# Moving the end of two attention stages into the stages behind them, in a four-stage kernel on one Trainium2 core

### What does this kernel compute?

```python
x = L0_attn_query                                   # (2, 1024, 128)
x = _layernorm(x + _L0_attn_ref(x, Wq, Wk, Wv, Wp, bp))   # 16 heads of 64
x = _layernorm(x + _L0_ffn_ref(x, ...))             # LN, 128 -> 512, silu, 512 -> 128, times 0.5
x = _layernorm(x + _L1_attn_ref(x, wq, wk, wv, wo)) # one head of 128
x = _layernorm(x + _L1_ffn_ref(x, ...))             # RMS norm, router, top 2 of 8 experts, one shared
```

### Which lines change?

- The last pair's output projection leaves `attend_heads`: `o_pair` and `wp_pair` become persistent, and `turn_o`, the copy, `times_wp` and the addition run in `quantised_ffn`, for both chunks with banks of their own, `times_wp` between the products of chunk 0.
- While the last pair of `attend_heads` runs, SP loads the feed-forward weights (8 DMAs behind its own last ones), DVE sums chunks 0 and 1, ACT takes their roots, DVE makes `h` for both and the weights, PE transposes the small rows and chunk 0 of `h`, ACT makes `h_turned` of chunk 0. Chunks 2 and 3 (the second batch) are summed and rooted in `quantised_ffn`.
- `attend_once`: within the last step only the output product, the addition and the sums of chunks 0 and 1 are left; their roots are taken once, after the step's exponentials, and `n_tok` is made between the value products. POOL takes over the normalisation of `X`. PE transposes chunk 0, and its `nt`, `nt_hi`, `nt_lo` are made in this block. Chunks 2 and 3 go to `mix_experts`.
- `mix_experts` begins with the output products of chunks 2 and 3; chunk 1 is transposed between them, 2 and 3 after chunks 0 and 1 of the shared expert. `route` moves behind chunk 1, `turn_gates` behind chunk 3, and POOL normalises `X` of chunks 2 and 3 after the shared expert.
- Many tiles now share one `arena`, which first holds the values `V` of the first attention; so the loads of the weights wait for the last `v_now`.

The core of the diff:

```diff
@@ attend_heads, sync: after the last step
+            def after():
+                for g in range(2):
+                    sp.wait_ge(v_in[g], 16 * PAIRS_ALL)
+                sp.dma_start(fq["q1"], a["L0_ffn_fc1_q"]).then_inc(fq["w_in"], 16)
+                sp.dma_start(fq["s1"], ...).then_inc(fq["w_in"], 16)
+                sp.dma_start(fq["q2"], ...).then_inc(fq["w_in"], 16)
+                sp.dma_start(fq["s2"], ...).then_inc(fq["w_in"], 16)
+                # and four small loads on rows_in
@@ tensor
             def after():
                 i = PAIRS_ALL
+                NF = fq["b1_rows"].shape[0]
+                pe.wait_ge(fq["rows_in"], 64)
+                pe.wait_ge(x_taken[1], x1_base(PAIRS_ALL - 1))
+                nc.tensor.transpose(bank_x[1][:, 0:NF], fq["b1_rows"][:], ident[0:NF, 0:NF])
+                nc.tensor.transpose(bank_x[1][:, NF:NF + 2], fq["affine_rows"][:], ident[0:2, 0:2]).then_inc(fq["cols_turned"], 1)
+                pe.wait_ge(fq["h_done"], 1)
+                for j in range(4):
+                    last = nc.tensor.transpose(bank_m[0][:, j * P:(j + 1) * P], fq["h"][:, 0, j, :], ident[:])
+                last.then_inc(fq["turned"], 1)
                 times_v(i - 1, 3, 0, 4 * UNITS)
-                for c in range(2):
-                    turn_o(i - 1, c, X0_END + 2 * c)
-                    times_wp(i - 1, c, X0_END + 2 * c + 1)
+                pe.wait_ge(wp_in, 32 * PAIRS_ALL)
@@ scalar
+                if last and s == 2:
+                    act.wait_ge(fq["eps_set"], 3)
+                    for b0 in range(2):
+                        root_of_input(nc, act, fq, b0)
@@ vector
+            def ffn_ahead(s, u):
+                if (s, u) == (2, 5):
+                    ...
+                    sums_of_input(nc, dve, X, fq, 0)
+                if (s, u) == (2, 6):
+                    sums_of_input(nc, dve, X, fq, 1)
+                if (s, u) == (3, 1):
+                    for g in range(2):
+                        dve.wait_ge(v_in[g], 16 * PAIRS_ALL)
+                if s == 3 and u in (1, 2):
+                    normalise_ffn(nc, dve, X, fq, u - 1)
+                if (s, u) == (3, 4):
+                    dve.wait_ge(fq["w_in"], 64)
+                    for w in "12":
+                        nc.vector.scalar_tensor_tensor(out=fq["w" + w], in0=fq["q" + w], scalar=-128.0, in1=fq["s" + w],
+                                                       op0=ALU.add, op1=ALU.mult).then_inc(fq[f"w{w}_ready"], 1)
@@ quantised_ffn, tensor
-            turn(0)
-            pe.wait_ge(w1_ready, 1)
+            for c in range(2):
+                turn_o(c)
             for c in range(CHUNKS):
                 first(c)                 # after products 0 and 1 of chunk 0: times_wp(0), times_wp(1)
@@ scalar
             for c in range(CHUNKS):
                 silu(c)
                 if c == 0:
+                    take_turned(1)
+                    for late in range(LATE, CHUNKS):
+                        root_of_input(nc, act, fq, late)
@@ vector
+            for c in range(2):
+                add_y(c)
+                sums_of_input(nc, dve, X, fq, LATE + c)
+            for c in range(2):
                 enter(c)
-                if c + 2 < CHUNKS:
-                    normalise(c + 2)
-                if c:
-                    leave(c - 1)
-                    finish(c - 1)
-            leave(CHUNKS - 1)
-            finish(CHUNKS - 1)
+            for c in range(LATE, CHUNKS):
+                normalise_ffn(nc, dve, X, fq, c)
+            leave(0)
+            finish(0)
+            enter(2)
+            enter(3)
+            for c in range(1, CHUNKS):
+                leave(c)
+                finish(c)
@@ attend_once
-        FINISH_AT = {(STEPS - 1, 0): 0, (STEPS - 1, 4): 1}
+        WO_AT = {(STEPS - 1, 0): 0, (STEPS - 1, 4): 1}
+            for c in range(EARLY):                       # gpsimd, at its end
+                normalise_input(nc, pool, X, ln, c)
+                    if step == STEPS and kt == TB - 3:   # tensor
+                        turn_tokens(0)
+                if step == STEPS - 1:                    # scalar, behind the step's last key tile
+                    act.wait_ge(eps_set, 2)
+                    for c in range(EARLY):
+                        root_of_variance(nc, act, ln, c, EPS_RMS)
-                    if (step, kt - 1) in FINISH_AT:      # vector
-                        finish(FINISH_AT[step, kt - 1])
-            for c in range(CK // 2, CK):
-                finish(c)
+                    if (step, kt - 1) in WO_AT:
+                        c = WO_AT[step, kt - 1]
+                        add_and_sum(nc, dve, X, ln, c, bank_m[c % 2])
+                    if step == STEPS and kt in (1, 3):
+                        normalise_tokens(nc, dve, X, persist["n_tok"], ln, kt // 2)
@@ mix_experts
-        GATES_AT = 2
+        ROUTE_AT, GATES_AT = 1, 3
+                if first_ffn:                            # gpsimd, behind its four chunks
+                    for c in range(LATE, CK):
+                        normalise_input(nc, pool, X, ln, c)
+            times_wo(LATE)                               # tensor
+            turn_tokens(1)
+            for c in range(LATE + 1, CK):
+                times_wo(c)
+            biases(0, 0)                                 # scalar
+            act.wait_ge(turned, 2)
+            nc.scalar.activation(nt[:, CH:2 * CH], bank_y[1][:], ACT.Copy, scale=nw).then_inc(nt_ready, 1)
+            take_hi(1)
+            root_of_variance(nc, act, ln, LATE, 1e-8)
+                            if c == 0 and f == 1:
+                                root_of_variance(nc, act, ln, LATE + 1, 1e-8)
+                            if c < 2 and f == 3:
+                                take_hi(c + 2)
+            add_and_sum(nc, dve, X, ln, LATE, bank_y[LATE])   # vector
+            take_lo(1)
+            add_and_sum(nc, dve, X, ln, LATE + 1, bank_y[LATE + 1])
+            for c in range(LATE, CK):
+                normalise_tokens(nc, dve, X, n_tok, ln, c)
+            nc.vector.memset(gates[0][:], 1.0).then_inc(gates_in[0], 16)
+            for c in range(LATE, CK):
+                dve.wait_ge(turned, c + 1)
+                nc.vector.tensor_scalar(nt[:, c * CH:(c + 1) * CH], bank_y[c][:], nw, None, ALU.mult).then_inc(nt_ready, 1)
+                take_lo(c)
@@ new functions (sums_of_input, root_of_input and normalise_ffn are the same for the other stage)
+def add_and_sum(nc, dve, X, ln, c, bank):      # one addition, 4 bn_stats, 4 bn_aggr
+def root_of_variance(nc, act, ln, c, eps_rms): # two Sqrt of 128x4
+def normalise_tokens(nc, dve, X, n_tok, ln, c):# one reciprocal, 4 tensor_scalar 128x128 into n_tok
+def normalise_input(nc, pool, X, ln, c):
+    pool.wait_ge(ln["n_ready"], c + 1)
+    nc.gpsimd.tensor_tensor(x, x, wide(ln["mv"][:, c, :, 0]), ALU.subtract).then_inc(ln["done"], 1)
+    pool.wait_ge(ln["done"], 2 * c + 1)
+    nc.gpsimd.tensor_tensor(x, x, wide(ln["rstd"][:, c, 0, :]), ALU.mult).then_inc(ln["done"], 1)
```

More of the change, by code:

```diff
@@ L567, in after @@
                     invert(i - 1, 3, qt)
-                for c in range(2):
-                    add_y(i - 1, c, X0_END + 2 * c + 2)
-                dve.wait_ge(x_taken[0], X0_END + 4)
             over_steps(dve, step, before, after)
@@ L1556, in _, with take_lo @@
             nc.vector.memset(eps[:], 1e-5).then_inc(eps_set, 1)
-            nc.vector.memset(gates[0][:], 1.0).then_inc(gates_in[0], 16)
-            for c in range(CK):
+            def take_lo(c):
                 cs = slice(c * CH, (c + 1) * CH)
@@ new lines, in build @@
+        persist["o_new"], persist["nt"], persist["xt"] = (part(B * S) for n in range(3))
+        persist["w_t"] = part(4 * P).rearrange("p (n e) -> p n e", e=P)
+        for which in ("nt_hi", "nt_lo"):
+            persist[which] = sb(which, [P, B * S], F32R)
+        ln = {"stats": sb("ln_attn_stats", [P, CK, 4, 6], F32), "mv": sb("ln_attn_mean_var", [P, CK, 4, 2], F32),
+              "std": sb("ln_attn_std", [P, CK, 2, 4], F32), "rstd": sb("ln_attn_rstd", [P, CK, 2, 4], F32),
+              "eps": sb("attn_eps", [P, 2], F32)}
@@ new lines, in root_of_variance @@
+def root_of_variance(nc, act, ln, c, eps_rms):
+    act.wait_ge(ln["moments"], c + 1)
+    nc.scalar.activation(ln["std"][:, c, 1, :], ln["mv"][:, c, :, 1], ACT.Sqrt, bias=ln["eps"][:, 1:2], scale=1.0 + eps_rms)
+    nc.scalar.activation(ln["std"][:, c, 0, :], ln["mv"][:, c, :, 1], ACT.Sqrt, bias=ln["eps"][:, 0:1]).then_inc(ln["rooted"], 1)
+def normalise_tokens(nc, dve, X, n_tok, ln, c):
+    dve.wait_ge(ln["rooted"], c + 1)
+    nc.vector.reciprocal(ln["rstd"][:, c, :, :], ln["std"][:, c, :, :]).then_inc(ln["inverted"], 1)
+    dve.wait_ge(ln["inverted"], c + 1)
+    for j in range(4):
+        t = 4 * c + j
+        last = nc.vector.tensor_scalar(n_tok[:, t, :], X[:, t, :], ln["mv"][:, c, j, 0:1], ln["rstd"][:, c, 1, j:j + 1],
+                                       ALU.subtract, ALU.mult)
```

(1 more changed line is left out.)

355 lines of the change are left out of this document (183 added, 172 removed).

### Where does the old version spend its time?

One profiled execution on the slowest core, in us unless ns is written; L12 is line 12 of the kernel. 1 busy time (PEld: TensorE's weight loads), 2 busy tenths in 40 slices (PEclk: granted clock), 3 DMA queues, 4 the chain that ended last, 5 costly groups with the idle time before them and its releaser, 6 DMA issues. The chain is left out here.

```text
span 1115.6 us, 25325 instructions
## 1 busy us (share of the span) xinstructions
PE 1038.6 (93%) x7983; PEld 855.6 (77%) x7983; DVE 839.0 (75%) x1699; ACT 652.1 (58%) x1319; POOL 683.8 (61%) x663
## 2 busy tenths in 40 slices
PE   6799999999999999999999999687997599999996
PEld 4678888888888888888888888455685477777774
DVE  5877887877787787787787787355765569888896
ACT  4556565565555555656565565454444587766774
POOL 4166876876876876777777786401221277767772
PEclk9999999999999999999999999988898799999998
DMA  5243533533633533534534433110000011212111
GB/s 125 51 97 75 123 85 71 130 78 71 130 79 74 129 78 80 120 78 88 112 78 97 107 75 67 32 42 1 0 1 1 20 60 63 88 56 75 57 38 38
DMA packets 57041, 80.09 MB, mean 72 GB/s; under 512 B 25956, under 2 KB 38048, under 8 KB 55968
## 3 DMA queue, kind: packets, MB, share of 16 engines
q1 hardware_dynamic: 54780, 78.97, 30.0%
q10 hardware_dynamic: 2220, 0.59, 0.3%
HBM read 19.43 MB, written 1.11 MB: 18 GB/s over the span
## 5 line engine op out<-in xcount | busy, mean ns | idle before, releaser
L617 POOL TENSOR_TENSOR probs_lo<-probs 128x512 f16<-128x512 f32 x384 | 420.1, 1108 | 195.2 <-ACT probs L450 193.5
L481 DVE TENSOR_REDUCE maxes<-bank_m 128x1 f32<-128x512 f32 x512 | 353.0, 690 | 138.2 <-PE bank_m L288 134.4
L450 ACT ACTIVATE probs<-bank_s 128x512 f32<-128x512 f32 x512 | 296.9, 608 | 266.1 <-PE bank_s L376 265.3
L369 PE MATMUL bank_s<-qa,ka 128*128 128x512 f32 x512 | 226.0, 441 | 5.7 <-DVE v_parts L528 2.5
L288 PE MATMUL bank_m<-ka,qa 128*128 128x512 f32 x512 | 204.9, 400 | 3.6 <-DMA ka<-tk_lo 3.3
L376 PE MATMUL bank_s<-qb,kb 65*128 65x512 f32 x512 | 205.8, 402 | 2.2 <-DMA qb<-negmax 2.2
L311 PE MATMUL bank_o<-v_now,probs 128*128 128x129 f16 x2048 | 200.6, 220 | 1.0 <-ACT o_parts L416 1.0
L1368 POOL TENSOR_TENSOR hidden_lo<-rectified,hidden_hi 128x512 fp32r<-128x512 f32 x112 | 155.6, 1406 | 60.7 <-ACT hidden_hi L1513 49.9
L311 PEld LDWEIGHTS bank_o<-v_now,probs 128*128 128x128 bf16 x2048 | 175.4, 97 | 21.9 <-issue 20.6
L307 PE MATMUL bank_o<-v_now,probs_lo 128*128 128x65 f16 x2048 | 184.7, 193 | 0.0
L288 PEld LDWEIGHTS bank_m<-ka,qa 128*128 128x128 f32 x512 | 158.6, 310 | 28.6 <-DMA ka<-tk_lo 3.7
(11 more groups left out here) (250 smaller groups left out, 1681.6 us busy)
## 6 DMA issues: line engine op xcount, KB each, us to landing
qa<-tq_hi SPq DMA_DIRECT2D x64, 256.0 KB, 3.8
v_now<-v_parts SPq DMA_DIRECT2D x32, 260.0 KB, 2.3
ka<-tk_hi SPq DMA_DIRECT2D x32, 256.0 KB, 2.9
ka<-tk_lo SPq DMA_DIRECT2D x32, 256.0 KB, 4.9
kb<-tk_hi SPq DMA_DIRECT2D x32, 256.0 KB, 5.0
qb<-tq_lo SPq DMA_DIRECT2D x32, 256.0 KB, 5.2
gates_on_all<-gate_rows SPq DMA_DIRECT2D x8, 1024.0 KB, 4.7
e_raw<-in_L_ffn_ew_dram SPq DMA_DIRECT2D x16, 256.0 KB, 3.0
```

What stands on the lines that cost most here:

```text
L369: nc.tensor.matmul(bank_s[u % 2][:], ka[h][:, ks], qa[h][:, qs], start=True, stop=False)
L450: nc.scalar.activation(probs[:, c, u, :], bank_s[u % 2][:], ACT.Exp, scale=SCALE).then_inc(exp_done, 1)
L481: nc.vector.tensor_reduce(maxes[:, j // 2, j % 2:j % 2 + 1], bank_m[j % 2][:], AX.X, ALU.max).then_inc(m_reduced, 1)
L617: nc.gpsimd.tensor_tensor(probs_lo[:, c, u, :], p, hi, ALU.subtract).then_inc(lo_pool, 1)
```

### How fast was the old version?

| | us |
|---|---|
| median of 3 runs | 1117.27 (1116.45 to 1118.58) |
| the profiled execution, its time | 1117.38 |
| its span, from first to last instruction | 1115.6 |
| PE busy | 1038.6 (93% of the span) |
| DVE, ACT, POOL busy | 839.0, 652.1, 683.8 |

### What was expected?

PE was taken as the bound except at stage borders, where it idles. The terms 2.2 - 11.3 + 0.4 - 16.0 + 4.3 = -20.4 us took the span from 1115.6 to 1095.2, so 1097 us; range 1089 to 1105.

### Did it help?

Change in run time: -1.4%.

| | before | changed |
|---|---|---|
| median (4 runs each, same chip) | 1116.86 us | 1102.24 us (1100.32 to 1103.78) |
| ratio, 95% interval | | 0.9863 (0.9844 to 0.9882) |
| profiled execution: time, span | 1117.38, 1115.6 | 1100.32, 1098.5 |

The account below looks back on a forecast made before the run.

Parts of the forecast that it names:

- the experts' pace: From the first product of the first expert to the end: no change, 0 us, POOL's normalisation lying under the gates' transposing.
- Part 2: Hand-over from first attention's last value product to first feed-forward product: 14.85 us shrinks to 3.55, gain 11.3, bounds 10.3 to 11.8.
- Part 3: Feed-forward stage: shorter first chunk at full clock, ACT's roots delaying chunk 1, shorter tail; +0.4 us in all.
- Part 4: Second attention: last value products start at 849.9 instead of 857.08, next block at 862.0 instead of 878.01; -16.0 us.
- Part 1: Last pair of first attention: ACT's table detour for four Sqrt, 3.5 us with 1.3 covered, plus small copies; +2.2 us.
- DVE's term: Last pair of first attention: DVE's sums and normalisations cost nothing under missing exponentials; without that cover, inversions delayed up to 2 us.
- Part 5: Expert stage up to the first expert: left-out work made up, ACT waiting for nt of chunk 2; +4.3 us, bounds +2 to +7.
- Rival A: DVE and POOL contention in second attention and expert stage eats up to 8 us, giving 1105; chance 0.2.
- B: Larger gain: cover in first attention holds, ACT does not lag in expert stage, DVE overlaps well; 1090 us, chance 0.14.
- C: No change to speak of: savings return as shared expert waits for chunk 2 and experts for POOL; chance 0.03.
- D: Slower: PE's clock falls in an early gap and stays at half through the feed-forward stage; +30, to 1127, chance 0.03.
- The table load: ACT's table switches in first attention and feed-forward: 1.28 us each by the row, without the skill's drain of about 1.38.

Follow-up runs that it names:

- experiment 2: Changed kernel with Identity in place of the four Sqrt in the first attention's last pair, so ACT loads no table there; 1101.54 us, ratio 0.9863.
- experiment 9: Changed kernel, but POOL computes hidden_lo of the shared expert's chunk 0 for only 64 of 512 columns; 1096.22 us, ratio 0.9815.
- 3: Changed kernel with the memset of the first gates moved ahead of DVE's first addition in the expert stage; 1098.81 us, ratio 0.9838.
- kernel 7: Changed kernel with the gates' memset ahead of DVE's first addition and ACT's nt_hi of chunk 2 behind chunk 1's second rectification; 1096.6 us, ratio 0.9835.
- 1: Changed first attention and feed-forward stage, with the second attention and expert stage of the kernel before; 1108.48 us, ratio 0.9936.
- 4: Changed kernel with ACT's nt_hi of chunks 2 and 3 moved behind the second rectifications of chunks 1 and 2; 1106.13 us, ratio 0.9912.
- 12: Changed kernel with memset ahead, nt of chunk 2 before the second normalisation, its nt_hi copy later, router's products in four pieces; 1096.62 us, ratio 0.9822.
- experiment 10: On top of kernel 7, the router's products split into four pieces between units of the shared expert; 1094.79 us, ratio 0.9807.

### Why was the prediction right in direction and range, and 5 us too low?

The sum was built of the right pieces, but three of its five parts lie outside their own bounds (1, 2 and 5). Parts 2, 3 and 4 gave 2.4 us more than forecast, parts 1 and 5 and the experts' pace 8.4 less. That these partly cancel is luck; part 5 alone was off by more than the total.

- **Part 2** (-11.3, bounds to -11.8, measured -12.3). The mechanism stood. The border took less than the 0.98 that I had taken; `o_pair` was done at 715.20, and PE started at 715.56. The lower of my two rows for a border (0.54) was the nearer one.
- **Part 3** (+0.4, measured +0.3) stood step by step. The full clock held in this trace, though not in all (below).
- **Part 4** (-16.0, measured -17.3): the mechanism and the start of the last value products stood; DVE, ACT and POOL overlapped better behind them by 1.2 us.
- **Part 1** (+2.2, bounds 0 to 3.5, measured +3.7): the detour itself was exact, 3.48 with 1.34 covered. What failed is that the sum has no term for the clock there: PE's gap of 2.37 us brought it down in this trace, at a price of about 1.5 us, and in each of the other ten with the same code. Part 3 says that "the clock had held through gaps of that size before 719". Between 700 and 719 the trace of before has no gap of PE over 1.00; earlier it has one of 2.52 (at 48.42) behind which the clock held, and one of 3.27 (at 55.98) behind which it fell. DVE's term, priced at "up to 2" without the cover, is 0.8 (experiment 2).
- **Part 5** (+4.3, bounds +2 to +7, measured +10.7) is where the forecast fell short, by mis-sized terms on the right chain. I had ACT waiting for `nt` of chunk 2 "which DVE makes after two normalisations and a memset", and put the first rectification of chunk 1 at 14.0; it came at 16.6, since the two normalisations took 6.2 us and not the 2.4 that they take alone (experiment 9), beside a memset of 1.76 (3). Then the step "chunk 1 done at 17.5" missed that a gap of 3.7 on PE halves the clock: chunk 1 was done at 22.6. Then `route` took 4.97 for 3.84. At its end the lag was 6.7 us (29.3 for 22.6), and 6.4 of it stayed to the first expert. Without POOL beside the normalisations part 5 is 38.1, and the forecast had 38.
- **Rival A** (contention, to 1105, 0.2) was the mechanism of most of that lag. But it had the price in the wrong place, and it was kept out of the sum. For part 5 it had 2 us for both normalisations together; they took 3.8 more than alone, and with the clock that follows 6.5. For part 4 it had 2 us for each; little of it came, since POOL had little to do there: 1.11 for the first normalisation, with POOL idle, 1.84 for the second, beside POOL's own. Rivals B, C and D did not come; D's mechanism did, in small: the clock fell behind the gap of part 1, but was back after 3.4 us.
- **The table load.** The Trainium skill (ScalarE: Activation LUTs, section What ACT_TABLE_LOAD costs) would have had 2.8 us more per detour. Load, four Sqrt and load fill 3.48 us here, 696.50 to 699.97. The row decides: no drain.
- The experts' pace changed by 0.5 us: POOL's normalisation did not lie under the gates but behind them, and PE waited 1.17 us for `hidden_lo` in the first expert.

### What carries over to other kernels?

When work moves under other work, price it by the row in which its neighbour on the other engine is busy, not by the quiet one, and put that price into the sum: here four small DVE operations went from 1.15 to 3.1 us beside POOL. On an engine that works in order, look for what stands in front of the instruction that others wait for and is not needed yet; moving one memset gave 3.0 us, moving one copy 3.6. And a gap on PE can cost more than its length: where the clock fell behind it, that added 1.5 us in part 1 and 2.5 in chunk 1 of part 5. A sum needs a term for it, or a second value with a chance, since the same gap did not always bring it down.

### What did the runs show of the hardware that I had not expected?

- The granted clock falls under a PE that the profile counts as 100% busy. With `route`, 16 products of 128x8 in one piece, it falls to 0.50 in the kernel before (3.3 us behind the first product) and in the 11 changed ones that have it so (0.5 to 2.7 us behind it; route then takes 4.6 to 6.6 us for 3.84), and stays there for 2.7 to 5.4 us behind the last one. Around the last two of four pieces between wide products it stays at 1.00. The windows of the kernel before:

```profile
886.90:890.10 3.20, 3.20 (x31) 3.20 (x29) 0.00 (x0) 3.12 (x5) 3.20 (x3) 1.00 0.00 0
890.10:893.50 3.40, 3.40 (x11) 2.82 (x11) 2.40 (x34) 1.32 (x3) 0.39 (x1) 0.51 0.00 0
```

- The same code, with the same gap before it, finds the clock up or down. Behind PE's gap of 2.19 us in chunk 1 of the feed-forward stage (ACT makes the roots there) it was 1.00 in the changed kernel and 0.57 in kernel 7 (and low in 1, 4 and 12 too: 4 of the 13 changed kernels), at a price of 1.7 us. That is a part of the spread of 1 to 7 us between the runs of one kernel. The window of the changed kernel, then that of kernel 7:

```profile
728.46:732.46 4.00, 4.00 (x32) 3.47 (x31) 0.40 (x2) 2.04 (x3) 0.00 (x0) 1.00 0.00 0
```

```profile
729.80:733.80 4.00, 4.00 (x17) 3.12 (x16) 0.40 (x2) 2.15 (x3) 0.00 (x0) 0.57 0.00 0
```

- A DVE operation of 0.29 us on 128x128 elements took 1.27 beside POOL's row of operations of about 1.3 us, and one on 128x16 took 1.17 (experiment 10). Each of the six ended 0.03 to 0.15 us behind the POOL operation that ran when it started, so it waits for that one's end, and its own size hardly counts. The reciprocal in the same row was not held: 0.26.
